# A one-column memset behind each gather, and 880 tiles instead of 888 in four of five passes

### What does this kernel compute?

```python
# layer 0: two GCN convolutions, then a projection
norm = edge_weight * rsqrt(deg_out[src] * deg_in[dst] + 1e-12)
h6 = relu(segment_sum((x @ W6)[src] * norm[:, None], dst) + b6)
h7 = relu(segment_sum((h6 @ W7)[src] * norm[:, None], dst) + b7)
x = layernorm(x + h7 @ Wp + bp)
# layer 1: channel and node gates (node gate: one scalar summed over edges)
# layer 2: edge MLP, mean over the edges of a row, GRU
msgs = silu(concat([x[row], x[col]]) @ W1.T + b1) @ W2.T + b2
agg = segment_sum(msgs, row) / (count + 1e-8)
x = layernorm(x + norm_of(gru(agg, x)))
# layer 3: forward and backward convolutions, 128 features each
y_f = segment_sum((x @ W_f.T)[row] * ew[:, None], col)
y_b = segment_sum((x @ W_b.T)[col] * ew[:, None], row)
x = layernorm(x + concat([y_f, y_b]) + bias)
```

### What was edited?

GpSimd gets a helper `space`, called behind every gather of the five passes except the first forty of pass one. It waits for the previous call's memset and writes zeros to one column (128 partitions x 1) of `tile_oh`, a buffer that is no longer read by then. Passes two to five run `TILES` = 110 octets = 880 tiles: 36 full turns of 24 and a rest of 16 tiles; the loops, semaphore counts and staging of all engines are adapted to that. Pass one keeps its 888 tiles. Core of the diff:

```diff
+    OCT = -(-T_MAX // RING)
+    TILES = OCT * RING
+    FULL_TURNS, REST = TILES // SPAN, TILES % SPAN
+    REST_GROUPS = REST // GROUP
+    before_pass = lambda k: T + TILES * (k - 1) if k else 0
...
+        spacer = tile_oh[:, :, :].rearrange("p g b -> p (g b)")[:, 0:1]
...
+            pool.sem_inc(S["spaced"], 1)
+
+            def space(n):
+
+                pool.wait_ge(S["spaced"], n + 1)
+                apart(pool, S["pool_waited"])
+                pool.memset(spacer, 0.0).then_inc(S["spaced"], 1)
+
             def gathers(k, table, width, free, base):
 
-                with pool.Fori(0, TURNS) as i:
-                    for u in range(SPAN):
+                def some(i, tiles):
+                    for u in range(tiles):
...
                         pool.indirect_dma_start(out=gbuf[:, u % RING, 0:width], out_offset=None, in_=table,
                                                 in_offset=bass.IndirectOffsetOnAxis(ap=stage_i[:, v, u % RING:u % RING + 1], axis=0)).then_inc(gd[u % RING], 16)
+                        space(i * SPAN + u + before_pass(k) - LONG)
+
+                with pool.Fori(0, FULL_TURNS) as i:
+                    some(i, SPAN)
+                some(FULL_TURNS, REST)
...
+                    if not first:
+                        space((i - 1) * LONG + u)
...
-            gathers(3, fwd_dram, P, S["mm"], 2 * T)
-            gathers(4, bwd_dram, P, S["mm"], 3 * T)
+            gathers(3, fwd_dram, P, S["mm"], before_pass(2))
+            gathers(4, bwd_dram, P, S["mm"], before_pass(3))
...
-                with pe.Fori(0, OCTETS) as i:
+                with pe.Fori(0, OCT) as i:
```

More of the change, by code:

```diff
@@ L37, in in_turns, with runs, in_groups @@
         turn(turns, False, True)
-def runs(g, lag, first, last):
-    return g >= lag if first else g < lag if last else True
+def runs(g, lag, first, last, groups):
+    return g >= lag if first else g - lag < groups if last else True
+def in_groups(engine, turns, turn):
+    turn(0, True, False)
+    with engine.Fori(1, turns) as i:
+        turn(i, False, False)
+    turn(turns, False, True)
 def staggered(engine, turns, lag, step):
@@ L114, in build @@
     NP = NB + 1
-    assert E <= (J - 1) * P and TAIL > 1 and NB % 2 and J % (2 * BATCH) == 0 and EXTRA < LONG_TURNS and OCTETS == LONG_TURNS * WIDE + 1 and T % BATCH == 0 and J // SPAN < TURNS - 1 and T <= 1000
+    assert E <= (J - 1) * P and TAIL > 1 and NB % 2 and J % (2 * BATCH) == 0 and EXTRA < LONG_TURNS and OCTETS == LONG_TURNS * WIDE + 1 and T % BATCH == 0 and J // SPAN == FULL_TURNS - 1 and REST % RING == 0 < REST and T <= 1000
     rec_d = nc.dram_tensor("records_by_dst", [P * J, WORDS], F32).ap()
@@ L301, in build @@
         n_sb = oh[:, 8:12, :].rearrange("p r n -> p (r n)").rearrange("p (q n) -> p q n", q=2)
-        names = """consts pads_set edges_in weights_in wt_turned wt_copied wt_stored dve_chain pe_chain
+        spacer = tile_oh[:, :, :].rearrange("p g b -> p (g b)")[:, 0:1]
+        names = """spaced consts pads_set edges_in weights_in wt_turned wt_copied wt_stored dve_chain pe_chain
         waited pool_waited act_waited first_staged totals_ready listed signs codes win_free acc_clear sums_ready sums_t sums_c sums_done sort_low sort_high sort_mm sort_out places table_in degrees locs_out locs_ready di_oh di_mm di_z root
@@ L317, in build @@
         FIRST_USES = LONG_TURNS + 1
-        THIRD_BASE = 16 * (FIRST_USES + OCTETS)
-        landed_before = lambda k, r: THIRD_BASE + (GROUP * 16 * TURNS if r < GROUPS else 0) + 16 * OCTETS * (k - 3)
-        STAGED = [0] + [OCTETS - WIDE + OCTETS * k for k in range(4)]
+        THIRD_BASE = 16 * (FIRST_USES + OCT)
+        landed_before = lambda k, r: THIRD_BASE + (GROUP * 16 * (FULL_TURNS + (r < REST_GROUPS)) if r < GROUPS else 0) + 16 * OCT * (k - 3)
+        STAGED = [0] + [OCTETS - WIDE + OCT * k for k in range(4)]
         blocks_in, blocks_out = ([sem(f"blocks_{n}{q}") for q in range(2)] for n in ("in", "out"))
@@ L647, in _ @@
                 pool.wait_ge(pair["h_out"][q], BASE["h_out"] + 16 * PAIRS)
-            gathers(1, h6_dram, D, S["mm"], T)
+            gathers(1, h6_dram, D, S["mm"], before_pass(1))
             link = Chain(pool, S["pool_chain"]).link
@@ L684, in _, with third_gathers @@
             pool.wait_ge(S["x2t_out"], 16 * PAIRS)
-            with pool.Fori(0, TURNS) as i:
-                for u in range(SPAN):
+            def third_gathers(i, tiles):
+                for u in range(tiles):
                     v = u // RING
@@ L694, in _ @@
                                             in_offset=bass.IndirectOffsetOnAxis(ap=stage_i[:, v, u % RING:u % RING + 1], axis=0)).then_inc(gd[u // GROUP], 16)
+                    space(i * SPAN + u + before_pass(2) - LONG)
+            with pool.Fori(0, FULL_TURNS) as i:
+                third_gathers(i, SPAN)
+            third_gathers(FULL_TURNS, REST)
             pool.wait_ge(S["g_agg"], PAIRS)
@@ L844, in scatter_pass @@
             def scatter_pass(k, kk, width):
-                with pe.Fori(0, OCTETS) as i:
+                with pe.Fori(0, OCT) as i:
                     for u in range(RING):
-                        n = i * RING + T * kk + u
+                        n = i * RING + before_pass(kk) + u
                         if u % 2 == 0:
@@ L916, in _, with second_pass @@
                 pe.matmul(bank[b][:, 0:HALF], ident_b[:, :], zeros.bitcast(BF16)[:, 0:HALF], start=True, stop=False, skip_group_check=True)
-            def second_pass(i, own, earlier):
-                for u in range(SPAN):
-                    n = i * SPAN + T + u
+            def second_pass(i, own, earlier, tiles=SPAN):
+                for u in range(tiles):
+                    n = i * SPAN + before_pass(1) + u
                     v, r = u // RING, u % RING
@@ L945, in _ @@
             second_pass(J // SPAN, False, True)
-            with pe.Fori(J // SPAN + 1, TURNS) as i:
-                second_pass(i, False, False)
+            second_pass(FULL_TURNS, False, False, REST)
             pe.wait_ge(S["sort_out"], 4)
@@ L1050, in l2_products @@
             def l2_products(i, first, last):
-                for g in range(2 if last else GROUPS):
+                for g in range(REST_GROUPS + 2 if last else GROUPS):
                     m = i * GROUPS + g
-                    if runs(g, 1, first, last):
+                    if runs(g, 1, first, last, REST_GROUPS):
                         h = g - 1
@@ L1067, in l2_products @@
                                 mm.then_inc(S["l2_p"], 1)
-                    if not last:
+                    if not last or g < REST_GROUPS:
                         pe.wait_ge(S["l2_oh"], i * SPAN + 4 * g + 4)
@@ L1073, in l2_products @@
                         mm.then_inc(S["l2_t"], 1)
-                    if runs(g, 2, first, last):
+                    if runs(g, 2, first, last, REST_GROUPS):
                         for u in range(GROUP):
@@ L1080, in l2_products @@
                             pe.matmul(bank[4 + u][:, 0:D + 1], oh[:, t % 12, :], msg[:, t % RING, :], start=True, stop=True).then_inc(S["l2_c"], 1)
-            in_turns(pe, TURNS, l2_products, 2)
+            in_groups(pe, FULL_TURNS, l2_products)
             pe.wait_ge(S["gru_rows"], 2)
@@ L1276, in stage_again @@
             def stage_again(octet, slot, index, pass_no):
-                act.wait_ge(S["mm"], octet * RING + T * pass_no - 2 * RING + 8)
+                act.wait_ge(S["mm"], octet * RING + before_pass(pass_no) - 2 * RING + 8)
                 stage(index, octet * RING, slot)
@@ L1289, in _ @@
                 raise_turn(i, False)
-            for octet in range(J // RING + 2, OCTETS):
+            for octet in range(J // RING + 2, OCT):
                 stage_again(octet, octet % 3, d_idx, 1)
@@ L1336, in _ @@
             act.activation(sm["spa"][:, 0:NB], sm["spa"][:, 0:NB], ACT.Sigmoid, bias=cols[:, 3:4]).then_inc(S["spa_out"], 1)
-            act.wait_ge(S["mm"], 2 * T + 8)
+            act.wait_ge(S["mm"], before_pass(2) + 8)
             act.wait_ge(S["s_ready"], 1)
@@ L1378, in _, with l2_functions @@
             staggered(act, PAIRS, 10, d4_functions)
-            def l2_functions(i, first, last, ending=False):
-                for g in range(1 if last else GROUPS):
-                    if not last:
+            def l2_functions(i, first, last):
+                for g in range(REST_GROUPS + 1 if last else GROUPS):
+                    if not last or g < REST_GROUPS:
                         act.wait_ge(S["l2_t"], i * GROUPS + g + 1)
@@ L1392, in l2_functions @@
                             act.activation(both, both, ACT.Silu).then_inc(S["l2_silu"], 1)
-                        if g % 2 == 0 and not last:
+                        if g % 2 == 0 and (g or not last):
                             slot = (g // 2 + 2) % 3
[L1395 to L1401, removed]
+                            stage(s_idx, slot * RING if last else (i * 3 + g // 2 + 2) * RING, slot)
```

(49 more changed lines are left out.)

### What did one profiled run look like?

How to read it: one execution, slowest core, us unless ns; L and a number is a source line. 1 busy time by engine, 2 the same in 40 slices (tenths; PEclk the granted TensorE clock), 3 DMA queues, 4 the chain that set the end, 5 groups by cost and what they waited for, 6 DMA issues and landing times. The chain is left out here.

```text
span 8580.7 us, 126078 instructions
## 1 busy us (share of the span) xinstructions
PE 5377.0 (63%) x23276; PEld 3748.0 (44%) x23277; DVE 4486.9 (52%) x12188; ACT 1774.9 (21%) x3217; POOL 4416.4 (51%) x4493
## 2 busy tenths in 40 slices
PE   5466666678888887976666666795344444334443
PEld 4333333345566665754555444453233333223332
DVE  8766666545555555965555555564333333333334
ACT  4100000026666661032222222342000000000000
POOL 0366666626666663015555555104666666666664
PEclk7566666689999998578888888896555555555555
DMA  2133333332222221332222222311121113111112
GB/s 80 45 103 102 102 104 102 108 107 83 83 82 84 82 83 32 117 123 74 73 74 75 71 71 72 74 32 45 54 55 47 45 44 45 44 44 44 45 44 61
DMA packets 310616, 612.38 MB, mean 71 GB/s; under 512 B 90042, under 2 KB 164102, under 8 KB 310344
## 3 DMA queue, kind: packets, MB, share of 16 engines
q0 software_dynamic: 185408, 469.86, 20.7%
q1 hardware_dynamic: 125064, 141.13, 5.4%
HBM read 566.94 MB, written 50.13 MB: 72 GB/s over the span
## 5 line engine op out<-in xcount | busy, mean ns | idle before, releaser
L854 PE MATMUL bank<-ring,oh 128*128 128x128 f32 x3552 | 1084.1, 460 | 1554.9 <-DVE oh L1832 690.6
L854 PEld LDWEIGHTS bank<-ring,oh 128*128 128x128 f32 x3552 | 822.6, 315 | 1816.5 <-issue 1452.1
L610 POOL DMA_INDIRECT ring<-h_table,stage_i x888 | 884.3, 996 | 635.2 <-issue 335.7
L1811 DVE TENSOR_TENSOR acc<-bank,acc 128x256 f32 x1776 | 753.8, 424 | 786.9 <-PE bank L927 404.8
L1847 DVE TENSOR_TENSOR acc<-bank,acc 128x128 f32 x1776 | 516.3, 291 | 1231.9 <-issue 613.9
L610 POOL DMA_INDIRECT ring<-fwd_table,stage_i x888 | 856.6, 965 | 520.2 <-issue 301.1
L610 POOL DMA_INDIRECT ring<-bwd_table,stage_i x888 | 853.3, 961 | 457.1 <-issue 225.6
L1272 ACT ACTIVATE ring<-big 128x889 f16<-128x889 f16 x840 | 830.9, 1032 | 513.4 <-PE bank L938 386.1
L938 PE MATMUL bank<-ring,big 128*128 128x445 f16 (+1 forms) x3360 | 823.5, 369 | 149.6 <-ACT ring L1272 127.5
L636 POOL DMA_INDIRECT big<-x_and_degree,stage_i x536 | 534.1, 996 | 425.0 <-PE bank L887 252.9
L1064 PE MATMUL bank<-big,oht 128*128 x2664 | 455.3, 335 | 446.1 <-ACT oht L1387 430.7
(11 more groups left out here) (437 smaller groups left out, 7734.8 us busy)
## 6 DMA issues: line engine op xcount, KB each, us to landing
big<-places_in_block SPq DMA_DIRECT2D x111, 256.0 KB
acc<-places_in_block SPq DMA_DIRECT2D x74, 384.0 KB
ring<-h_table,stage_i POOLq DMA_INDIRECT x888
ring<-fwd_table,stage_i POOLq DMA_INDIRECT x888
ring<-bwd_table,stage_i POOLq DMA_INDIRECT x888
big<-x_and_degree,stage_i POOLq DMA_INDIRECT x536
h_table<-hq SPq DMA_DIRECT2D x50, 128.0 KB, 1.7
x_table<-ring SPq DMA_DIRECT2D x25, 256.0 KB, 2.1
```

Source lines behind the costliest of these rows:

```text
L610: pool.indirect_dma_start(out=gbuf[:, u % RING, 0:width], out_offset=None, in_=table, in_offset=bass.IndirectOffsetOnAxis(ap=stage_i[:, v, ...
L854: pe.matmul(bank[u % 4][:, 0:width], oh[:, u % 4, :], gbuf[:, u, 0:width], start=True, stop=True).then_inc(S["mm"], 1)
L1811: dve.tensor_tensor(to, bank[u % 4][:, 0:width], to, ALU.add).then_inc(S["accd"], 1)
```

### How fast was the old version?

| what | value |
| --- | --- |
| time, median of 3 | 8578.81 us |
| profiled execution | 8582.43 us, span 8580.7 us |
| busy share | TensorE 63%, VectorE 52%, GpSimd 51%, ScalarE 21% |
| mean granted TensorE clock | 0.71 of full speed |
| DMA | 71 GB/s, mean; software queue 20.7% of 16 engines' span |
| pass one, 888 gathers | first 40 from 275.2 us; the other 848 start from 400.77 to 1752.2 us, 1.59 us each |
| pass two | 1873.9 to 3271.4 us |
| pass three | 3825.7 to 5411.5 us, 1.79 us each |
| pass four | 5889.1 to 7204.5 us |
| pass five | 7205.9 to 8514.9 us |

### Did it help?

The kernel needs nearly the same time, 0.45% more.

The changed kernel takes 8614.74 us, median of eight runs (8601.13 to 8619.57), beside 8578.71 us for the kernel before. The ratio is 1.0045, with a 95% interval of 1.0034 to 1.0056: slower by 36 us, 0.45%. The forecast was 8258 us with 7990 to 8600 us around it.

A forecast was written before the change was run, and what follows sets the result against it. The prediction took GpSimd's gather cadence plus its holes to bound the kernel: 8579 us less 51 for dropped tiles and 270 for closed holes gives 8258 us, between 7990 and 8600.

The forecast's parts named there:

- What bounds the passes: All passes: GpSimd's gather cadence, 1.25 us unhindered (0.95 busy, 0.30 between), plus holes; 1.575 us per tile in pass two.
- What the holes are: VectorE and TensorE are held up while gathers are written without a pause, and let go when GpSimd stops (3.50 us).
- That the memset gives a pause: Behind each gather: a 0.10 us memset raises the cadence to about 1.38 us and closes holes, saving 270 us.
- the sum: Gain if every hole closes: pass one 181 us, two 172, four 91, five 84, together 528 us.
- What the helper costs: Some 4,370 memsets on GpSimd, 0.10 us each with 0.03 us between; in pass three they fit in 4.41 us of slack.
- The eight tiles fewer: Eight padding tiles removed in each of four passes, all on the path: 51 us saved.
- The strongest way to the other side: Holes stay, memsets lengthen stretches between them by 0.13 us per gather: 227 us more, less 51, 8755 us; slower 0.17.

### Why was the prediction wrong?

The forecast was that a memset behind each gather makes a pause that closes the passes' holes, for 270 us, beside 51 us for the tiles dropped. The memset made no pause, and the three instructions that it brings for GpSimd's sequencer cost 85 to 105 us, more than the 66 us that the tiles saved: 8614.74 us, beside 8578.71 us before.

- **What bounds the passes: right.** The forecast took each pass as a cadence of 1.25 us per gather plus holes. The changed kernel has the same: its median start-to-start time in pass four is 1.252 us and its mean 1.495 us.
- **What the holes are: right for passes four and five, not for pass two.** The forecast said that VectorE and TensorE are held up while gathers are issued without a pause, and it read this off one hole in pass four. VectorE's sequencer shows it there: plain register instructions took 0.70 us in the hole and 0.01 to 0.06 us right after it, and pass four has 575 such late instructions (0.6 to 0.8 us each). When a second memset, waiting for the first, stretched the cadence to 2.05 us, none was left but 7 register loads that take 0.60 us anyway. What makes them late was not found. In pass two, which the forecast took for the same case and booked with 172 us, gathers follow each other as closely, but of the 284 us by which they start late only 7 lie at a late instruction.
- **That the memset gives a pause: wrong, and this is the step that failed.** The forecast let the cadence rise from 1.25 to 1.38 us, called that a pause, and booked 270 us for closing a bit more than half of the holes. The memset of 0.12 us fell into the 0.30 us between two gathers, where 0.19 us remained, and the cadence stayed at 1.25 us. The surplus over it did not shrink in any pass: 0.23 us per tile before and 0.24 after in pass four, 0.32 and 0.37 in pass two. (One product of the sum is off too: 848 x 0.21 is 178 us, not 181. It changes nothing.)
- **What the helper costs: the main cause of the outcome.** The forecast priced the memset by its time on the engine. On the cadence that price is zero. The cost is that of three more instructions per gather for GpSimd's sequencer: a register instruction, one that waits and increments, and the memset. With the helper emptied and the 880 tiles kept, the kernel took 0.9924 times the time of the kernel before (0.9905 to 0.9942); with the memset replaced by a bare semaphore increment, so that nothing is written, 1.0022 (1.0011 to 1.0034); with the memset, 1.0028 (1.0018 to 1.0037) on a chip that takes as long for the kernel before, and 1.0045 on the faster chip of the result. The added instructions so cost 1.0 to 1.2%, 85 to 105 us, against the 0.76% that the tiles save (0.8%, about 69 us, in a second pair, in which TensorE's loop of pass two was also written out twice). A bare semaphore increment alone behind each gather already cost 0.4 to 0.5% (ratio 0.9978).
- **How they cost it: seen in part, not shown.** GpSimd, which had no late instruction in passes four and five, gets some 270 to 320 in each. VectorE's fall from 575 to 224 in pass four, but the gain does not reach the end: in place of VectorE's one-hots (690.6 us) TensorE now waits there most for the gathers (573.9 us in pass four, 544.9 in pass five), and the two passes take 5 to 18 us more than with the tiles alone. That GpSimd's lateness is what holds the gathers is likely but not shown: with one increment behind each gather it had 260 late instructions in pass four too, and the pass took 1301.5 us, no more than expected without any. Half of the loss and more lies in pass two: there the helper adds 41 us (47 with the increment in place of the memset), and taking it out of that pass alone gives all of it back (1414.6 us beside 1414.5 without any). GpSimd has only 8 late instructions in that pass, so this loss is not theirs, and its mechanism stays open. What the trace shows is that TensorE's idle time rises from 252 us with the tiles alone to 283 us, counting gaps over 0.3 us, and its busy time from 1149 to 1160 us, since some of its matmuls run at half speed after long holes. In the execution of the result, TensorE's granted clock was 1.00 (2.4 GHz) from 2030 to 2038 us, with TensorE busy for 6.65 of 8 us; after a hole of 4.26 us it was 0.50 (1.2 GHz) from 2044.0 to 2049.4 us, and 1.00 again from 2049.6 us.
- **The loop branch: a theory that fell.** The added idle time of pass two stood behind TensorE's own branches (47 us before, 85 after). The Trainium skill ("Runtime: NRT & Kernel Launch", "Instruction fetch mechanics") says that a taken branch whose target lies outside the prefetched window stalls the engine until the target page is fetched. The runs do not bear it out as the cause of this loss: with half the branches the idle time moved elsewhere (near them 86 to 37 us, elsewhere 196 to 234 us) and the helper added 39.4 us, for 40.6 with all of them. The instruction queue moved 119 packets in the whole run before and 125 after, far fewer than the late instructions, so a refetch through that queue does not explain them.
- **The eight tiles fewer: right.** Forecast 51 us, 0.6%; measured 0.76% with an interval of 0.58% to 0.95%, with the helper emptied and the tiles kept. It is hidden in the result because the added instructions cost more.
- **The strongest way to the other side, 8755 us,** had the right sign and the wrong mechanism. It let the holes stay, rightly, and let the memsets lengthen the cadence between them, which they did not.
- **What stays open:** why a sequencer instruction takes 0.70 us in passes four and five while GpSimd issues gathers at 1.25 us, and seldom in pass two at the same cadence; why more instructions on GpSimd move this from VectorE to GpSimd; and what lengthens pass two.

### What carries over to other kernels?

An instruction that fits into an engine's idle gap makes no pause, and a price of zero on the engine can still be a price in its sequencer: count the waits, increments and register instructions that come with it, above all beside a stream of gathers. One hole read in one pass does not speak for the other passes: count in each before a gain is booked there. Before paying for a pause, look whether start-to-start time changes at all; here it stayed at 1.25 us with one memset and rose to 2.05 us with two, and neither was a bargain. When a change has two parts, time each alone: the tiles alone would have made this kernel 0.76% faster.

### What did the runs show of the hardware that was not expected?

- In passes four and five register and semaphore instructions of VectorE, 0.01 to 0.06 us as a rule, take 0.70 us each, in stretches of up to 13 us, while gathers are issued at 1.25 us start to start. With the cadence at 2.05 us they are gone. The cadence alone does not bring them: in pass two, at 1.25 us too, VectorE has 8 beside its register loads.
- A second short memset behind a gather, waiting for the first, costs 0.80 us per gather and 27% of the kernel; the first costs nothing in cadence. What counts is whether GpSimd's sequencer can spend the 0.56 us that it needs for the next gather while one is under way: the next gather begins 0.19 us after a single memset and 0.74 us after one that waited for its neighbour.
